# Residual adds of four rows of a macaron block: by VectorE instead of by TensorE's identity products, with new orders of all engines

**Trace summary.** How to read it: one execution, slowest core, us unless ns; L and a number is a source line. 1 busy time by engine, 2 the same in 40 slices (tenths; PEclk the granted TensorE clock), 3 DMA queues, 4 the chain that set the end, 5 groups by cost and what they waited for, 6 DMA issues and landing times.

```text
span 118.3 us, 2101 instructions; the slowest of 8 cores (117.4 to 118.3 us)
## 1 busy us (share of the span) xinstructions
PE 114.3 (97%) x586; PEld 91.6 (77%) x586; DVE 93.9 (79%) x345; ACT 80.7 (68%) x223; POOL 73.6 (62%) x100
## 2 busy tenths in 40 slices
PE   3999999999999999999999999899999999999986
PEld 2477888888888788788989777756998788878864
DVE  0438999999889987875995668777679998988991
ACT  4618486779796765586457799644984789997520
POOL 7414749550598999989767847542332246899900
PEclk9999999999999999999999999999999999999999
DMA  2999920000000000000000000000000000000003
GB/s 58 146 219 281 324 114 0 0 0 3 6 0 0 3 0 6 0 0 0 3 0 0 0 6 0 0 0 0 0 6 0 6 0 0 0 0 0 0 6 89
DMA packets 2331, 3.76 MB, mean 32 GB/s; under 512 B 264, under 2 KB 1032, under 8 KB 2320
## 3 DMA queue, kind: packets, MB, share of 16 engines
q1 hardware_dynamic: 2320, 3.63, 11.6%
HBM read 3.37 MB, written 0.26 MB: 31 GB/s over the span
## 4 chain that ended last, share of the span: by engine, by line
PE 88%; DMA 5%; DVE 2%; ACT 1%; issue 1%; SPq 1%; DVEq 0%
PE h L892 19%; PE h L898 19%; PE h L896 19%; DMA w_raw<-w 5%; PE bank_S L871 3%; PE bank_T L847 2%; PE bank_S L793 2%; PE bank_G L793 2%; PE bank_U L861 1%; PE bank_U L793 1%; PE h L907 1%; PE bank_S L847 1%; ACT gT_rows L666 1%; PE bank_T L793 1%; PE bank_G L834 1%
## 5 line engine op out<-in xcount | busy, mean ns | idle before, releaser
L592 POOL TENSOR_TENSOR gated<-gated 128x512 f32<-128x512 f32 x33 | 42.6, 1306 | 10.8 <-ACT gated L710 8.0
L728 ACT ACTIVATE gate<-h 128x256 f32<-128x256 f32 x96 | 35.3, 383 | 12.1 <-PE h L898 11.6
L892 PE MATMUL h<-w_h,xT_h 128*128 128x512 f32 x96 | 40.3, 419 | 0.0
L898 PE MATMUL h<-w_l,xT_h 128*128 128x512 f32 x96 | 37.9, 395 | 0.0
L896 PE MATMUL h<-w_h,xT_l 128*128 128x512 f32 x96 | 37.9, 395 | 0.0
L1077 DVE SCALAR_TENSOR_TENSOR gated<-h,comb_z,gate 128x256 f32<-128x256 f32 x56 | 26.0, 480 | 5.4 <-ACT gate L728 5.0
L898 PEld LDWEIGHTS h<-w_l,xT_h 128*128 128x128 f32 x96 | 18.0, 188 | 4.4
L892 PEld LDWEIGHTS h<-w_h,xT_h 128*128 128x128 f32 x96 | 18.1, 188 | 4.1 <-issue 0.7
L896 PEld LDWEIGHTS h<-w_h,xT_l 128*128 128x128 f32 x96 | 18.1, 189 | 3.0
L710 ACT ACTIVATE gated<-gated,comb_z 128x256 f32<-128x256 f32 x34 | 16.3, 505 | 0.3 <-DVE comb_z L1063 0.3
L1073 DVE TENSOR_TENSOR gated<-h,gate 128x256 f32<-128x256 f32 x40 | 15.6, 411 | 1.0 <-ACT gate L728 1.0
(11 more groups left out here) (246 smaller groups left out, 215.9 us busy)
## 6 DMA issues: line engine op xcount, KB each, us to landing
w_raw<-w SPq DMA_DIRECT2D x8, 256.0 KB, 7.2
params_rows<-params SPq DMA_DIRECT2D x1, 641.5 KB, 9.4
ident_x<-x SPq DMA_DIRECT2D x1, 256.0 KB, 8.8
out<-ident_x SPq DMA_DIRECT2D x4, 64.0 KB, 1.6
ident_x<-x SPq DMA_DIRECT2D x1, 200.0 KB, 2.6
ident_x<-x SPq DMA_DIRECT2D x1, 128.0 KB, 6.8
last_raw<-w_last SPq DMA_DIRECT2D x1, 16.0 KB
```

The source lines that it names most:

```text
L592: ins = pool.tensor_tensor(g[:, 0:2, :], g[:, 0:2, :], g[:, e:e + 2, :], ALU.add)
L728: wait._wait_ge(act.activation(gate[:, b % RING, :], h_bank[b % RING][:, H:2 * H], ACT.Sigmoid), h_done, b + 1).then_inc(gate_done, 1)
L892: ins = pe.matmul(to, xT_h[:, r, :], w1_h[:, e, :], start=True, stop=False)
L898: pe.matmul(to, xT_h[:, r, :], w1_l[:, e, :], start=False, stop=True).then_inc(h_done, 1)
```

**Timings so far.**

| | before |
|---|---|
| time, median of 3 runs | 120.27 us (120.2 to 120.5) |
| profiled execution: time, span of its slowest core | 119.83 us, 118.3 us |
| granted TensorE clock, all cores | 1.00 |
| busy: TensorE, VectorE, ScalarE, GpSimd | 114.3, 93.9, 80.7, 73.6 us |
| 12 to 60 us: TensorE, VectorE busy | 48.00, 42.38 us of 48 |
| 68 to 76 us: TensorE, VectorE, ScalarE busy | 7.67, 6.18, 7.33 us of 8 |
| 76 to 84 us: TensorE, VectorE, ScalarE busy | 7.82, 5.71, 4.35 us of 8 |
| 111 to 118.3 us: TensorE, VectorE busy | 5.83, 4.40 us of 7.3 |

**Reference program.**

```python
x = L0_attn_x                                     # (4, 1024, 128) float32
x = x + 0.5 * ffn(layernorm(x), Wg, W1, b1, Wo, bo)
x = x + attn(layernorm(x), Wq, Wk, Wv, Wfc, bfc, gamma, beta)
x = x + 0.5 * ffn(layernorm(x), Wg, W1, b1, Wo, bo)

def ffn(x, Wg, W1, b1, Wo, bo):                   # 8 experts, hidden 256, top 2
    gate_scores = softmax(x @ Wg.T)
    topk_val, topk_idx = top_k(gate_scores, 2)
    topk_val = topk_val / (topk_val.sum(-1, keepdims=True) + 1e-9)
    comb = (one_hot(topk_idx, E) * topk_val[..., None]).sum(-2)
    for e in range(E):
        a, b = split(x @ W1[e].T + b1[e], 2)
        out += ((a * sigmoid(b)) @ Wo.T + bo) * comb[..., e:e + 1]

def attn(x, ...):                                 # q, k, v; causal softmax
    out = softmax(mask(q @ k.T / sqrt(128))) @ v
    return (_layer_norm(out + v) * gamma + beta) @ Wfc + bfc
```

**Change tried.** RESID_PE loses rows 4 to 7: down() issues no identity product for them, residual() makes bo * sum + x on VectorE, and finish() adds it in place of bo * sum. The order of beats, the tables of the four engines and the assignment of PSUM banks are all rewritten; the number of beats and of every other operation stays as it was. The diff, cut:

```diff
-BEAT_RUNS = [(0, 0, 1), (1, 0, 2), (0, 1, 2), (1, 2, 3), (0, 2, 4), (1, 3, 4), (2, 0, 3), (1, 4, 5), (0, 4, 5),
...
-             (8, 5, 7), (10, 0, 2), (9, 6, 7), (8, 7, 8), (10, 2, 4), (9, 7, 8), (11, 0, 1), (10, 4, 7), (11, 1, 4),
-             (10, 7, 8), (11, 4, 8)]
+BEAT_RUNS = [(0, 0, 1), (1, 0, 2), (0, 1, 4), (1, 2, 4), (2, 0, 2), (1, 4, 5), (0, 4, 5), (2, 2, 4), (1, 5, 6),
...
+             (9, 3, 4), (8, 7, 8), (9, 4, 5), (10, 1, 2), (9, 5, 6), (10, 2, 5), (9, 6, 8), (10, 5, 6), (11, 0, 1),
+             (10, 6, 8), (11, 1, 8)]
...
-RESID_PE = [4, 5, 6, 7, 8, 9, 10, 11]
+RESID_PE = [8, 9, 10, 11]
...
 PE_STAGES = {
...
-    95: "gT 8, gT 9, dn 8, dn 9, gT 10, dn 10, gT 11, dn 11, warm_end 0, warm_end 2, warm_end 1",
+    95: "gT 9, gT 10, gT 8, warm_end 2, dn 8, dn 9, dn 10, gT 11, dn 11, warm_end 1, warm_end 0",
...
 ACT_STAGES = {
...
-    89: "raw 11 0",
-    91: "raw 11 1",
-    95: "gT 8, gT 9, gT 10, gT 11",
+    93: "raw 11 0, raw 11 1",
+    95: "gT 9, gT 8, gT 10, gT 11",
...
 DVE_STAGES = {
...
-    32: "resid 3",
-    33: "resid 0",
-    43: "g_total 2",
-    47: "resid 2",
...
-    54: "resid 1",
...
+    25: "resid 2, w2 2",
...
+    32: "resid 4",
+    34: "resid 1",
+    36: "resid 5",
+    40: "resid 0, g_total 2",
+    42: "resid 3",
...
-    59: "fin 4, max 0 0, a_stat 2, max 1 0, a_mean 2, inv 0, rows 0, a_norm 2, y_stat 0, y_mean 0, g_total 6",
+    59: "fin 4, a_stat 2, max 0 0, a_mean 2, max 1 0, a_norm 2, g_total 6, resid 6, inv 1, bfc",
+    60: "resid 7",
...
-    91: "last 1",
+    93: "last 1",
     95: "last 2, last 3, g_total 11, fin 8, fin 9, fin 10, fin 11",
```

More of the change, by code:

```diff
@@ L146 @@
 PE_STAGES = {
[L147 to L175, removed]
-    95: "gT 8, gT 9, dn 8, dn 9, gT 10, dn 10, gT 11, dn 11, warm_end 0, warm_end 2, warm_end 1",
[28 rows of a table added]
 }
 ACT_STAGES = {
[L179 to L182, removed]
+    -1: "lasth, sel, wgh, bc 1, xT 0, wh 0, wh 1, bc 3, wh 2",
@@ L183 @@
+    2: "wh 3, bc 5, bc 7, sig 0, wh 4",
     4: "xT 1",
[L184 to L202, removed]
@@ L203 @@
-    59: "qv 0, qv 1, exp 0 0, pT 0 0, exp 1 0",
-    60: "aT 2",
[L205 to L223, removed]
-    89: "raw 11 0",
-    91: "raw 11 1",
-    95: "gT 8, gT 9, gT 10, gT 11",
+    11: "wh 5, wh 7, wh 6",
+    14: "xT 2, raw 0 4, sig 1, raw 0 0",
+    15: "raw 0 1",
+    16: "raw 0 2, raw 0 3",
+    18: "raw 0 5, raw 1 0",
+    20: "raw 1 1",
+    22: "raw 1 2, sig 2",
+    23: "raw 1 3",
+    24: "raw 1 4",
+    25: "raw 2 1",
+    26: "raw 1 5",
+    27: "raw 2 2",
+    29: "raw 2 3",
@@ new lines @@
+    30: "raw 2 0",
+    37: "M",
+    42: "gT 1",
+    45: "gT 0",
+    50: "gT 2, scaled, gT 3",
+    53: "consts",
+    55: "gT 5",
+    56: "gT 4",
+    58: "aT 0, aT 1",
+    59: "qv 0, qv 1, exp 0 0, exp 1 0",
+    60: "aT 2",
+    61: "pT 0 0, gT 6",
+    63: "qv 2, pT 1 0, exp 2 1, gT 7, exp 2 0, yT 0, aT 3, qv 3, pT 2 1, aT 4, pT 2 0, xT 3, exp 3 1, exp 3 0, pT 3 1, yT 1, pT 3 0, sig 3, qv 4",
+    66: "yT 2",
+    67: "xT 4",
+    69: "raw 8 1",
+    70: "yT 3, sig 4, raw 8 4, xT 5, raw 8 2",
@@ L227 @@
+    72: "raw 8 5",
+    73: "sig 5, raw 8 0",
+    74: "raw 8 3",
+    75: "raw 9 2, raw 9 1",
+    76: "raw 9 0",
+    77: "raw 9 3",
+    79: "raw 8 6, raw 8 7",
+    80: "raw 10 1",
+    81: "xT 6, raw 10 2",
+    83: "raw 10 0, raw 10 3",
+    85: "sig 6",
+    93: "raw 11 0, raw 11 1",
+    95: "gT 9, gT 8, gT 10, gT 11",
 }
 DVE_STAGES = {
-    -1: "f_stat 0, lastl, f_mean 0, sub 0, wg_sub, f_norm 0, wl 0, xT 0, wgl, sub 2, wl 1, f_stat 1, top 0, f_mean 1, below 0, sub 4, w0 0",
-    1: "f_stat 2, f_norm 1, wl 3",
@@ L231 @@
[L231 to L241, removed]
-    20: "below 2",
[L243 to L247, removed]
-    32: "resid 3",
-    33: "resid 0",
-    43: "g_total 2",
@@ L251 @@
-    47: "resid 2",
-    49: "g_total 3",
-    52: "fin 0",
-    54: "resid 1",
-    55: "fin 1, a_stat 0, g_total 5, a_mean 0, fin 2, g_total 4, fin 3, a_stat 1, a_mean 1, a_norm 0",
-    57: "a_norm 1, bfc, fin 5",
-    59: "fin 4, max 0 0, a_stat 2, max 1 0, a_mean 2, inv 0, rows 0, a_norm 2, y_stat 0, y_mean 0, g_total 6",
-    61: "y_norm 0",
-    63: "fin 6, a_stat 3, max 2 0, max 2 1, a_mean 3, both 2, g_total 7, inv 1, rows 1, a_norm 3, total 2, fin 7, a_stat 4, a_mean 4, x2 0, f_stat 3, f_mean 3, a_norm 4, y_stat 1, f_norm 3, y_mean 1, max 3 0, inv 2, xT 3, y_norm 1, max 3 1, both 3, x2 1, f_stat 4, f_mean 4, top 3, total 3, below 3, inv 3, f_norm 4, rows 2, places 3, w0 3, y_stat 2, y_mean 2",
```

**Outcome.** Change in run time: +1.4%.

The changed kernel takes 122.22 us, median of 4 runs, against 120.32 us for the kernel before: the ratio is 1.0144, with a 95% interval of 1.0109 to 1.0179. It is slower, by 1.4%. The profiled execution took 122.52 us. Its cores span 117.5 to 121.0 us, where those of before span 117.4 to 118.3 us: the best core lost 0.1 us, the slowest 2.7 us, and the metric takes the slowest.

A forecast was written before the change was run, and what follows sets the result against it. TensorE was taken to bound the stretch where the change acts (12 to 60 us). Removed products gave 0.8 us less, the tail 0.5 us more, the rest even: 0.3 us less, 119.9 us, range 119.2 to 120.8 us.

The forecast's parts named there:

- the removed identity products are worth 0.8 us on the path: Rows 4 to 7 on TensorE: eight fewer matmul instructions, 0.89 us, of which 0.8 us counted on the path.
- the tail grows by 0.5 us: Row 11's scalings and first VectorE pair now follow beat 93, delaying the last pairs: about 0.5 us more.
- start and attention, ordered anew, are even: Start and attention part in their new orders: taken as even, with a small lean to the better.
- VectorE's added work is off the path: Four residuals of about 0.54 us on VectorE, 2.2 us, off the path: two near 40 us, two at beats 59 and 60.
- The way to a slower time that I named, waits in attention: Tail loses 0.7 us and TensorE waits 0.7 us more in attention, giving 120.9 us; chance of slower 0.25.

**Why the prediction was wrong.**

The forecast was 119.9 us, 0.3 us faster, in a range of 119.2 to 120.8 us; the kernel took 122.22 us against 120.32 us, 1.4% slower, outside the range.

**The main cause.** The new orders hold two faults that have nothing to do with moving the residual adds of rows 4 to 7 to VectorE (the split, below), and together they cost about 2 us; the rest of the change gives some 0.4 us back. First, the residual of row 2, which the kernel made on VectorE already, moved from beat 47 to beat 25, into the middle of the steps that compute the expert weights of rows 4 to 7. It pushed one small step 0.4 us back, to 0.06 us behind the start of a long GpSimd addition; the step then took 1.28 us, where it takes 0.38 us without that residual and 0.18 us in the kernel before; the product behind it came late and TensorE waited. Beats 28 to 36 took 6.70 us in place of 5.60 us on all cores. With that one entry moved to beat 38 they took 5.60 us and the kernel 121.11 us (1.0049 of before, where the changed kernel stood at 1.0144). Second, the new start: the entries of all engines' tables ahead of and right behind the first beat. With them put back as well the kernel took 119.89 us (0.9967 of before), 0.8% less; and the new start put into the kernel before, with the split, took that from 0.9964 to 1.0042, 0.8% more. Which of these entries costs, no run separates.

**What the new start does.** Each expert's weights get a row subtracted, expert 0's by VectorE, expert 1's by GpSimd. In the order of before ScalarE makes the high part of expert 0 first, which waits for VectorE's first subtraction, and evacuates the row that GpSimd needs only behind it, so GpSimd's first subtraction starts 2.01 to 2.18 us after VectorE's on all cores. In the new order that evacuation comes first, and GpSimd starts 0.66 to 1.42 us after VectorE, on four cores when its weights land (core 1 is one), on four when its row is there. Before, core 1 (start us, us):

```profile
7.78 0.69 DVE L957 TENSOR_TENSOR w_raw<-w_raw,bank_U 128x512 f32<-128x512 f32 x1 [2.43 <-DMA w_raw<-w]
...
8.46 0.60 DVE L975 TENSOR_SCALAR xn<-ident_x,f_mean_var,f_rstd 128x127 f32<-128x127 f32 x2
...
9.79 1.29 POOL L574 TENSOR_TENSOR w_raw<-w_raw,last_rows 128x512 f32<-128x512 f32 x1 [3.38 <-ACT last_rows L666]
...
10.75 0.41 PE L892 MATMUL h<-w_h,xT_h 128*128 128x512 f32 x1
```

and in the changed kernel, core 1:

```profile
8.95 0.69 DVE L961 TENSOR_TENSOR w_raw<-w_raw,bank_G 128x512 f32<-128x512 f32 x1 [3.21 <-DMA w_raw<-w]
...
9.60 1.26 POOL L578 TENSOR_TENSOR w_raw<-w_raw,last_rows 128x512 f32<-128x512 f32 x1 [2.80 <-DMA w_raw<-w]
9.63 1.57 DVE L979 TENSOR_SCALAR xn<-ident_x,f_mean_var,f_rstd 128x127 f32<-128x127 f32 x2
...
13.45 0.48 PE L896 MATMUL h<-w_h,xT_h 128*128 128x512 f32 x1
```

From VectorE's first subtraction to the first expert matmul it was 2.97 us and became 4.50 us on this core, the only one of the eight whose normalisations met GpSimd. On six of eight cores the low part of expert 1, on VectorE, met GpSimd's second subtraction, 1.52 to 1.66 us in place of 0.67: GpSimd's low part of expert 2 stood between its first two subtractions before and no longer does, so the second follows the first after 2.5 to 3.6 us on seven cores, in place of 3.9 to 4.6 us. Before, no core showed either meeting. So the start costs between 0.15 us (from the first subtraction to beat 8 on the quietest core, 11.92 against 11.77 us) and 0.97 us (the slowest, 13.07 against 12.10), and the time is that of the slowest core.

On two engines at once: a VectorE operation with two SBUF inputs, or a normalisation of 128x127, that began within a GpSimd addition or subtraction of over 0.6 us ended just behind it, however short it was: the step on 32 elements at 41.04 us, where the addition ended at 40.98; the first normalisation of core 1 at 10.95 us, where the subtraction ended at 10.86, and the second right after it. In the eight profiles 1174 such operations began more than 0.3 us ahead of the end of the GpSimd operation, and 1166 of them ended 0.01 to 0.56 us behind that end; the other eight had begun within 0.003 us of it and were through in 0.17 us. VectorE's statistics, reductions and reciprocals, with one SBUF input, were not held: all 1636 that began in the same way ended first, in 0.14 to 0.30 us. The Trainium skill, page "SBUF — State Buffer", section "Who interferes with whom", states this as a rule: an operation with two SBUF inputs, or one in a two-port mode, and a GpSimd operation that reads SBUF share a port pair as an exclusive lock, and the second to issue blocks fully. The 1.28 us of a step on 32 elements agrees. One kind of row differs, and there the measurement decides: 24 steps with two SBUF inputs began 0.53 to 0.63 us into a GpSimd power on 128x4, 1.01 us long, and took their 0.16 us all the same.

**Step: the removed identity products are worth 0.8 us on the path.** Mis-sized for the old orders, open for the new ones. (Eight instructions at 0.45 us for four are 0.90 us, not 0.89.) With the split alone, all else in place, the kernel took 120.16 us (0.9964 of before) and the trace gave back 0.17 us: the products of rows 6 and 7 saved nothing (beats 63 to 64 took 11.27 us with and without them), since TensorE waits there for attention's results, those of rows 4 and 5 saved 0.34 us, and the residual of row 4, held by a GpSimd addition for 1.39 us, cost 0.16 us in beats 40 and 41. In the changed kernel beats 36 to 72 became 1.23 us shorter, of which 0.2 us is a product moved ahead. How much of the other 1.0 us is the eight instructions and how much the new order is not shown: no run had the new orders with the identity products.

**Step: the tail grows by 0.5 us.** Wrong in sign: from the last beat (95) to the end it took 8.12 us on seven cores (9.20 on one with a late output store) in place of 8.36. The last pairs did start later against beat 95 (2.00 us behind it in place of 1.72), but took 1.66 us in place of 2.17, and GpSimd had finished 1.3 us before they began. Before, its last sum ran beside them:

```profile
111.66 0.73 POOL L604 TENSOR_TENSOR g_sum<-gated 128x256 f32<-128x256 f32 x1
```

I had taken the 2.17 us as the price of the four operations; it was their price beside GpSimd. That no run changes alone, but it is the meeting told above, and all eight cores show both lengths.

**Step: start and attention, ordered anew, are even.** This is the step that failed. It set aside every table entry outside the tail. From VectorE's first subtraction to beat 8 it missed 0.41 us on the mean core and 0.97 us on the slowest, in beats 8 to 20 0.5 us, in beats 28 to 36 1.10 us; in beats 36 to 72 it missed a gain. Of the 0.5 us some 0.4 us is a wait at beat 20 that looks like the one above: a weights step of rows 2 and 3, on two elements, takes 0.71 us in place of 0.15, on all eight cores. No run takes this wait away. Core 1, VectorE then GpSimd:

```profile
32.29 0.71 DVE L1056 SCALAR_TENSOR_TENSOR z_den<-exp_z 128x2 f32<-128x2 f32 x1
...
31.70 1.29 POOL L596 TENSOR_TENSOR gated<-gated 128x512 f32<-128x512 f32 x1 [3.38 <-ACT gated L714]
```

**Step: VectorE's added work is off the path.** Nearly: 0.16 us for the residual of row 4 with the split alone, and nothing that the trace shows for the other three. What cost was the old residual that moved, which I did not price; it was in the diff. The way to a slower time that I named, waits in attention, did not occur.

**What stays open.** From the first subtraction to the end the mean core lost 0.8 us; the metric lost 1.7 to 1.9 us. The spread of the start over the cores is part of the difference. The landing of the first block of weights is another: in the two profiled executions it came at 5.45 to 7.68 us before and at 6.21 to 8.85 us after, but the load is issued alike in all kernels, and other kernels with the old start had up to 8.81 us, so I count this as chance. Some cores also had a late output store (the end 0.7 us or more later: 9 of 40 cores in the profiles of the changed kernel and the four kernels made from it, none of 24 in those of the kernel before and the two made from it); no run tells whether that is chance.

**What to carry to other kernels.**

When an engine's order is rewritten, price every entry that moves, not only those the change is about: look at which small operations stand in a chain that another engine waits for, and what runs on GpSimd at that moment, since 0.2 us of VectorE work can become 1.3 us. An order that ties a long GpSimd operation to VectorE's own progress keeps the same distance on every core (2.01 to 2.18 us here); one that leaves it to a load or to a third engine does not (0.66 to 1.42 us), and on eight cores the worst meeting counts. Work removed from the busiest engine is worth its length only where that engine isn't waiting; test it alone before the orders are redone.

**What the runs showed of the hardware.**

Two cores with a late start lost clock as well. In the changed kernel with row 2's residual after beat 38, core 3 (TensorE, PE, waited 2.43 us for the normalisation that met GpSimd; columns: stretch, us, PE, PEld, DVE, ACT, POOL, granted clock, DMA):

```profile
7.87 0.40 PE L808 MATMUL bank_T<-last_l,to_expert 128*128 128x512 f32 x1
10.70 0.44 PE L765 MATMUL bank_S<-ident_x,xn 128*128 128x128 f32 x2 [2.43 <-DVE xn L980]
```

```profile
9.00:10.00 1.00, 0.00 (x0) 0.00 (x0) 1.00 (x3) 0.00 (x0) 0.96 (x1) 1.00 0.98 323
...
11.00:12.00 1.00, 1.00 (x7) 0.80 (x6) 0.41 (x1) 0.83 (x3) 0.00 (x0) 0.89 1.00 242
12.00:13.00 1.00, 1.00 (x5) 0.82 (x3) 0.91 (x3) 1.00 (x3) 0.00 (x0) 0.50 0.95 298
...
18.00:20.00 2.00, 2.00 (x9) 1.68 (x8) 1.09 (x3) 1.10 (x3) 0.00 (x0) 0.85 0.00 0
```

TensorE stood idle for 2.43 us, resumed, and then ran at a granted clock of 0.50, the 1.2 GHz level, from about 12 us until past 18 us; that core spanned 122.1 us, the others 117.5 to 119.5 us. The kernel before with the split and the new start did the same on its core with 2.52 us of idle time (122.9 us); in the changed kernel a core that idled 2.17 us kept 1.00. The meeting with GpSimd is about 1.0 us of these idle times, and weights that landed late are most of the rest: in the kernel before with the split and its own start, two cores whose weights landed at 8.53 and 7.94 us idled 1.23 and 1.22 us there and kept 1.00. How often this occurs is open, and the new start may not be its only way: one execution of the kernel before, 122.72 us, had a core with a mean clock of 0.986. The Trainium skill, page "TensorE: Matmul & The Clock Gate", tells that an idle TensorE falls to the lower level (section "What's actually happening"); the traces of the two cores agree.
